# Token sums of both attentions turned around the first key product, queries copied before the turned latents, second attention written out on TensorE

### Which function is being tuned?

```python
def _L0_attn_ref(x, W_K, W_Q, W_V, W_O):        # 16 heads of 128
    k = jnp.einsum('ihd,bpd->biph', W_K, x)
    q = jnp.einsum('ihd,bpd->biph', W_Q, x)
    v = jnp.einsum('ihd,bpd->biph', W_V, x)
    scores = jnp.einsum('biph,biqh->biqp', k, q)
    ...                                          # causal mask, softmax
    z = jnp.einsum('biqp,biph->biqh', attn, v)
    return jnp.einsum('df,bqf->bqd', W_O, z_flat)

def _L1_attn_ref(hidden_states, q_proj_w, kv_a_proj_w, kv_a_ln_w, kv_b_proj_w, o_proj_w):
    ...                                          # keys and values come from 128 latents per token
    compressed = hidden_states @ kv_a_proj_w.T
    kv = _rmsnorm(compressed[..., :KV_RANK], kv_a_ln_w) @ kv_b_proj_w.T
    ...                                          # scores with a shared rotary part, causal softmax
    return out @ o_proj_w.T

h = _L0_tok_ref(x, ...)
h = h + _L0_attn_ref(_layernorm(h), ...)
h = h + _L0_ffn_ref(_layernorm(h), ...)
h = h + _L1_attn_ref(_layernorm(h), ...)
h = h + _L1_ffn_ref(_layernorm(h), ...)
```

### Which lines change?

It acts at four places.

1. First attention: one token tile of `hidden` (4 transposes) is turned ahead of head 0's key product, the other three (12 transposes) behind it.
2. Second attention: tile 0 is turned ahead of the latents' transposes, tiles 1 and 2 behind head 0's key product, tile 3 behind head 1's.
3. Second attention: ScalarE copies the rotary part and the queries of head 0 before the turned latents, and the keys behind them.
4. Second attention: TensorE's 16 heads are all written out, without a loop.

```diff
--- before.py
+++ after.py
@@ -740,6 +740,10 @@
                         if not first(j, 2):
                             latent_z(j - 2, s)
                         queries_out(n, j)
+                        if first(j):
+                            act.wait_ge(lat_rows_turned, 1)
+                            nc.scalar.activation(lat_rows[:], bs[:, :].rearrange("p (t c) -> p t c", t=TILES),
+                                                 ACT.Copy).then_inc(lat_rows_ready, 1)
                     act.wait_ge(a["k_done"], j + 1)
                     nc.scalar.activation(later(dense(kT)), packed(bk), ACT.Copy).then_inc(a["k_used"], 1)
                     if n == 1 and not first(j):
@@ -859,9 +863,6 @@
             act.wait_ge(lat_turned, 1)
             nc.scalar.activation(spread(latT), dense(bs), ACT.Copy,
                                  scale=cols_s[:, 2 * KI:2 * KI + 1]).then_inc(latT_ready, 1)
-            act.wait_ge(lat_rows_turned, 1)
-            nc.scalar.activation(lat_rows[:], bs[:, :].rearrange("p (t c) -> p t c", t=TILES),
-                                 ACT.Copy).then_inc(lat_rows_ready, 1)
             over_blocks(act, HEADS, head(1))
             last_z(1)
             table(ACT.Silu, 3)
@@ -1422,9 +1423,9 @@
             def turn(dst, src, start, size):
                 return mm(dst, src, ident[0:size, 0:size], is_transpose=True, start=start, stop=False)
 
-            def hidden_over(n):
-
-                for t in range(TILES):
+            def hidden_over(tiles):
+
+                for t in tiles:
                     for o in range(KD):
                         turn(acc[o][:, tok(t)], hidden[:, t, o * P:(o + 1) * P], t == 0, TT)
 
@@ -1497,6 +1498,8 @@
                 if first(j):
                     pe.wait_ge(x_step_ready, 1)
                 keys(w).then_inc(a["k_done"], 1)
+                if first(j):
+                    hidden_over((1, 2, 3))
                 if not first(j):
                     pe.wait_ge(a["v_used"], j)
                     pe.wait_ge(a["pt_ready"], j)
@@ -1556,6 +1559,10 @@
                 else:
                     pe.wait_ge(a["k_used"], j)
                 mm(bk[:, 0:NL], w[:, 512:640], lat_step, start=True, stop=True).then_inc(a["k_done"], 1)
+                if first(j):
+                    hidden_over((1, 2))
+                if at(j, 1):
+                    hidden_over((3,))
 
                 def copied():
 
@@ -1590,7 +1597,8 @@
                 if n == 0:
                     over_blocks(pe, HEADS, head0)
                 else:
-                    over_blocks(pe, HEADS, head1, lead=4)
+                    for j in range(HEADS):
+                        head1(j, j % 2, j // 2)
                     last_latent_head()
                 project(n, HEADS - 2, 0, HEADS // 2 - 1)
                 pe.wait_ge(A[n]["pt_ready"], HEADS)
@@ -1616,7 +1624,7 @@
 
             by_tile(0, first_queries0, first_values)
 
-            hidden_over(0)
+            hidden_over((0,))
             attention(0)
 
             def down0_tile(j, s, t):
@@ -1744,7 +1752,7 @@
             last.then_inc(lat_turned, 1)
 
             queries(1, wring[0], only(TILES - 1)).then_inc(A[1]["q_done"], 1)
-            hidden_over(1)
+            hidden_over((0,))
             pe.wait_ge(latT_ready, 1)
             for t in range(TILES):
                 last = nc.tensor.transpose(bs[:, t * P:(t + 1) * P], latT[:, slots(t)], ident[:])
```

### Where does the old version spend its time?

How to read it: one execution, slowest core, us unless ns; L and a number is a source line. 1 busy time by engine, 2 the same in 40 slices (tenths; PEclk the granted TensorE clock), 3 DMA queues, 4 the chain that set the end, 5 groups by cost and what they waited for, 6 DMA issues and landing times. The chain is left out here.

```text
span 597.5 us, 13410 instructions
## 1 busy us (share of the span) xinstructions
PE 577.2 (97%) x4940; PEld 404.4 (68%) x4940; DVE 462.8 (77%) x849; ACT 273.2 (46%) x494; POOL 213.8 (36%) x178
## 2 busy tenths in 40 slices
PE   8999999999999999999999998999999999989996
PEld 4447777666777666678888887555555555558884
DVE  4886998998999999577655565787768778789985
ACT  2156445445544445464444323433333333577773
POOL 3230445554445554427644431000000000027995
PEclk9999999999999999999999999999999999999999
DMA  8941677556666665000320004355454545000001
GB/s 241 344 150 28 230 281 277 211 210 241 257 250 249 208 212 183 21 0 1 95 57 0 1 1 124 103 142 139 137 157 125 139 135 135 20 1 1 1 2 61
DMA packets 28434, 77.24 MB, mean 129 GB/s; under 512 B 7297, under 2 KB 9345, under 8 KB 28401
## 3 DMA queue, kind: packets, MB, share of 16 engines
q1 hardware_dynamic: 28400, 76.81, 39.8%
HBM read 75.77 MB, written 1.02 MB: 129 GB/s over the span
## 5 line engine op out<-in xcount | busy, mean ns | idle before, releaser
L527 POOL TENSOR_TENSOR rstd<-mv,half 112x1 f32<-112x1 f32 x32 | 19.3, 604 | 216.7 <-DVE mv L935 206.2
L1449 PE MATMUL bank<-xT,wring 128*128 128x384 f32 (+1 forms) x304 | 94.1, 444 | 1.0 <-ACT xT L682 0.6
L547 POOL TENSOR_TENSOR regB<-regB 128x1536 bf16<-128x1536 bf16 (+1 forms) x18 | 49.9, 2773 | 112.3 <-DVE regB L1056 112.3
L1449 PEld LDWEIGHTS bank<-xT,wring 128*128 128x128 f32 x304 | 52.4, 190 | 33.8 <-issue 10.0
L1465 PEld LDWEIGHTS bank<-wring,xT 128*128 128x128 f32 x512 | 59.8, 192 | 5.2 <-issue 1.0
L1465 PE MATMUL bank<-wring,xT 128*128 128x128 f32 x512 | 60.6, 275 | 0.7 <-DVE smT L1026 0.4
L548 POOL TENSOR_TENSOR regA<-regB 128x1536 bf16 (+2 forms) x18 | 50.8, 2822 | 2.8 <-POOL regB L547 2.2
L1415 PE MATMUL acc<-zT,woring 128*128 128x448 f32 x128 | 51.5, 545 | 0.0
L760 ACT ACTIVATE sm<-sm 128x28 f32<-128x28 f32 x32 | 7.2, 226 | 90.0 <-DVE sm L1014 90.0
L1415 PE MATMUL acc<-hT,woring 128*128 128x448 f32 x112 | 45.1, 546 | 0.0
L1643 PE MATMUL bank<-xTlo,tring 128*128 128x448 f32 x120 | 43.9, 366 | 0.0
(11 more groups left out here) (207 smaller groups left out, 1234.6 us busy)
## 6 DMA issues: line engine op xcount, KB each, us to landing
wring<-wqkv SPq DMA_DIRECT2D x16, 768.0 KB, 6.2
regB<-wf SPq DMA_DIRECT2D x16, 768.0 KB, 7.6
wg<-wg SPq DMA_DIRECT2D x16, 768.0 KB, 8.9
regB<-words SPq DMA_DIRECT2D x128, 66.0 KB, 2.2
woring<-wo SPq DMA_DIRECT2D x32, 256.0 KB, 3.1
wring<-wq SPq DMA_DIRECT2D x16, 384.0 KB, 3.6
krT<-scales SPq DMA_DIRECT2D x16, 192.0 KB, 3.4
regB<-scales SPq DMA_DIRECT2D x16, 192.0 KB, 3.4
```

The source lines that it names most:

```text
L527: nc.gpsimd.tensor_tensor(rstd[:, t:t + 1], mv[:, t, 1:2], half[:, 0:1], ALU.pow).then_inc(rstd_ready, 1)
L547: link(nc.gpsimd.tensor_tensor(qr[:, cc], absw[s][:, cc], qd[:, cc], ALU.add))
L1449: return mm(packed(bq, tiles), w[:, k * P:(k + 1) * P], later((spread, dense)[n](xT[:, k, :], tiles)), start=(k == 0), stop=(k == KD - 1))
```

### What were the times without the change?

| what | value |
|---|---|
| median of 3 runs | 599.47 us |
| the profiled execution | 599.21 us |
| its span | 597.5 us |
| TensorE (PE) busy | 577.2 us, 97% of the span |
| VectorE (DVE) busy | 462.8 us, 77% |
| ScalarE (ACT) busy | 273.2 us, 46% |
| GpSimd (POOL) busy | 213.8 us, 36% |
| granted TensorE clock | 0.999 |

### What did the forecast say?

TensorE was taken to bound both attentions, so filling its idle time gains 0.6 (first attention) + 1.65 (second, first heads) + 1.5 (loop) = 3.75 us: 599.5 - 3.75 = 595.7 us, range 594.2 to 598.2.

### What happened to the run time?

Run time went down by 0.54%.

| | before | changed |
|---|---|---|
| median of 20 runs | 599.09 us (597.84 to 600.38) | 595.47 us (593.18 to 599.27) |
| ratio | | 0.9946, 95% interval 0.9933 to 0.9958 |
| the profiled execution | 599.21 us | 593.18 us |
| its span | 597.5 us | 591.4 us |
| TensorE busy | 577.2 us | 575.9 us |

The ratio is worth 3.2 us (2.5 to 4.0). The profiled execution of the changed kernel is the fastest of its 20, and its trace is 6.1 us ahead, so the trace has to be read by stage before it is compared with the time.

What follows compares the result with a forecast made beforehand.

Steps and rivals of the forecast that it cites:

- The main cause: Both attentions: TensorE, busy for 97% of the span, is the bound; the gain is at most the idle time filled.
- The largest term: Second attention, heads 0 and 1: moved transposes and earlier key copy remove waits, -1.23 and -0.42 us, together -1.65 us.
- The loop: Second attention: five rounds begin with 0.3 us explained only by issue; writing them out saves 1.5 us.
- The first attention's head 0: Twelve transposes fill the scores' 0.67 us wait for the key copy; 0.6 us counted, as VectorE is busy.
- twelve transposes of 0.106 us: Both attentions, head 0: twelve moved transposes take 1.28 us; in the second, what follows comes forward by that.
- stalls in the straight code of twelve more heads: Second attention: instruction fetch stalls 0.4 us a head, adding 4.8 us, time 602.0 us; slower by over 0.3%: chance 0.07.
- Little should be given back: Behind both attentions: TensorE stays the busiest engine, so little of the 3.75 us gain should be lost.

### Why was the prediction right?

The time was forecast at 595.7 us, 3.75 less than before, and 595.47 was measured, 3.6 less by the medians and 3.2 (2.5 to 4.0) by the ratio. The main cause was forecast too: TensorE sets the time in both attentions, and the change takes idle time away from it while its work stays the same. Two places make most of it, the second attention's first two heads, where transposes now stand in the waits for the key copies (1.69 us), and the turns of its loop (1.75 us). By the traces nearly all that is gained at a place is still there at the end. Point by point:

- The largest term was to be the second attention's head 0, where the scores waited 1.23 us and head 1's weighted latents 0.63 us for key copies: 1.65 us. Both traces of the changed kernel show 1.69 and 1.68 us gained at the scores, and that part alone took 597.85 us against 599.20 (ratio 0.9978, 0.9967 to 0.9988), with all of the 1.69 us still there at the end of its trace. Both halves of it are needed: with the transposes moved but the latents still copied first, the scores came only 1.14 us earlier and 0.47 us of waiting stayed.
- The loop was put at 1.5 us. It was 1.75: mis-sized by a sixth, because the forecast took the sum of TensorE's idle time from the list of waits, 0.34 us for most rounds, while four of the five rounds cost 0.38 us each when they are measured from start to start. The loop written out alone took 597.47 us against 599.20 (ratio 0.9966, 0.9952 to 0.9979).
- The first attention's head 0 was put at 0.6 us, its wait of 0.67 us less something for a busy VectorE. The scores came 0.75 us earlier, and four heads later 0.74 and 0.79 us were left in the two traces of the changed kernel. Nothing was taken back there, by VectorE or by a new wait of 1.5 us for the load of head 2's weights: three waits of 0.34, 0.44 and 0.28 us around head 2 went away for it. With the first attention's head 0 changed alone 0.55 us were left, and why is open. Its own time, 598.70 against 599.20 us, is inside the noise (ratio 0.9997, 0.9980 to 1.0013), so for this term only the traces speak.
- The forecast moved things by twelve transposes of 0.106 us, 1.28 us. They are worth 1.16 from start to start. This changed nothing, since TensorE had its eight other transposes to do meanwhile.
- Slower was to come from stalls in the straight code of twelve more heads, 0.4 us a head. The loop held ten, heads 4 to 13, and no stall showed: the second attention of the changed kernel has two waits of 0.2 us marked as issue in all.
- "Little should be given back" is the step that does not quite hold. At the three places the two traces of the changed kernel gain 4.2 us (0.74 and 0.79, 1.69 and 1.68, 1.75); by the time it is 3.2 to 3.6. One of them shows where the rest can go: it lost 1.62 us to a granted clock of 0.5 for about 3.4 us at the start of the first feed-forward block.

That the total came out within 0.3 us is in part luck. The three terms were together 0.4 to 0.5 us too small and what is given back, 0.6 to 1.0 us, was left out of the sum, which work against each other; and the 599.47 us that the sum starts from lie 0.4 us above the median of 20 runs. The terms themselves do not rest on it: the three parts, each run alone, have ratios 0.9966, 0.9978 and 0.9997, together 0.0059 or 3.5 us.

How often the clock takes something back can be looked at only roughly, by a bound on the mean granted clock of a run that was chosen after the runs were seen. Of 28 runs of the changed kernel the 15 with a mean clock of 0.998 or more have a median of 594.87 us and the 13 others 596.8; of 46 runs of the kernel before whose clock is on record, the 31 with such a clock have 598.95 and the 15 others 599.32. At the high clock the difference is 4.1 us, near the 4.2 of the traces. Whether the change makes such a drop more likely (13 of 28 runs; 15 of 46 of the kernel before, 12 of 49 of the other kernels that were run) is not settled by these numbers, and where in those runs the clock fell is not known: nothing was run that takes the waits before the drop away.

The profiled execution alone would have misled: it ended 6.1 us ahead, of which 1.94 stood there before the first instruction that the change moves. In eight traces that start lay between 40.32 and 42.39 us, in code that none of the kernels changes.

### What carries over to other kernels?

Where one engine is busy all the time, look for work of its own that only has to be done by some later point, and put it behind the product whose copy the next step waits for; check by the timeline that it takes at least as long as the wait, and bring the copy itself forward by doing first, on the copying engine, what the next step needs first. Cut a loop on TensorE behind long matmuls: here that hid its turns as well as writing the loop out did (1.72 against 1.75 us gained). And take gains of a few microseconds from differences at the same instruction in two traces, stage by stage, since the start alone moved by 2 us from one execution to the next.

### What did the runs show of the hardware?

- A turn of a loop on TensorE cost 0.38 us where 64 matmuls of 28 columns in 0.83 us stood before it, and about 0.01 us (1.72 against 1.75 us gained over five rounds) where eight matmuls of 448 columns in 3.1 us did.
- A granted clock fell behind two short waits and cost more than both: in one of eight traces, after TensorE had waited 0.40 and 0.69 us, it was granted at 0.5 for about 3.4 us, and 1.62 us were lost, while seven traces with the same two waits kept it. That these waits brought it down is not shown. The Trainium skill, "TensorE: Matmul & The Clock Gate", section on the HAM clock gate, says that the array's clock is halved when the array has been idle, and that how many matmuls run at the low clock differs from run to run of the same kernel. With the second the traces agree: the same stretch lost 1.62 us in one of them and nothing in the others. Of the first they show no more than the order, two waits of 1.09 us together and then the fall.
- A wait that a load ends can be long and cost nothing: the one ahead of head 2's queries took 1.51 us, and the way from head 0's scores to head 2's was as long as without it (21.48 against 21.47 us), since waits of 0.34, 0.44 and 0.28 us went away for it.
